# Residual share of groups 4 and 5 on GpSimd and VectorE, and merged rotation products

### Which function is being tuned?

```python
def _L0_attn_ref(u, a_params, B_w, C_w, D):
    lambdas = _cayley_circulant_eigenvalues(a_params, n)   # |lambda| = 1
    Bu = jnp.einsum('bsd,nd->bsn', u, B_w)
    def step(h, bu_t):
        Wh = ifft(lambdas * fft(h)).real
        return Wh + bu_t, Wh + bu_t
    _, hs = scan(step, h0, swapaxes(Bu, 0, 1))
    return einsum('sbn,dn->bsd', hs, C_w) + D * u

x = layernorm(x + attn(x))
# router: softmax over 8 experts, top 2; a shared expert and 2 of 8 routed ones, 128 -> 256 -> 128, exact GELU
x = layernorm(x + shared(x) + sum of the two experts, weighted by their probabilities)
```

### Which lines change?

`FRONT` goes from 6 to 4, so that groups 4 and 5 leave out the skip matmul and take the product by GpSimd and the sum by VectorE, as the later groups do. The wait of `from_state` on these sums is rewritten for the new bounds. The two state products lie in two neighbouring PSUM banks of one tensor, and one VectorE instruction over 1024 columns multiplies both with the cosine and sine; the turn after the scan is one instruction of 1024 columns as well. `rotated` so has three pieces instead of five.

```diff
@@ -78,7 +78,7 @@
 EPS = 1e-5
 TAB = 4 + 8 * 2
 LAG = 6
-FRONT = LAG
+FRONT = 4
 DW, BATCH = 8, 4
 SIZES = [BATCH] * (FULL // BATCH) + [FULL % BATCH] * (FULL % BATCH > 0)
 SIZES += [2] * (REST // 2) + [1] * (REST % 2)
@@ -193,11 +193,15 @@
         def sems(name, n):
             return [sem(f"{name}{i}") for i in range(n)]
 
-        bank = [ctx.enter_context(nc.psum_tensor(f"bank{i}", [P, 512], F32)) for i in range(8)]
-        ps_xT, ps_x1T, ps_b1, ps_b2, ps_r, ps_misc, ps_sh, ps_sy = bank
+        def ps(name, banks):
+            return ctx.enter_context(nc.psum_tensor(name, [P, banks * 512], F32))
+
+        states = ps("states", 2)
+        ps_xT, ps_x1T, ps_r, ps_misc, ps_sh, ps_sy = (ps(f"bank{i}", 1) for i in range(6))
+        ps_b1, ps_b2 = (states[:, i * 512:(i + 1) * 512] for i in range(2))
         ps_lg = ps_misc[:, 0:PT * E]
         ps_rank = ps_misc[:, PT * E:PT * E + (PT + 1) * NB]
-        ps_t, ps_h, ps_y = (ps_x1T, ps_xT), (bank[2:4], bank[4:6]), bank[6:8]
+        ps_t, ps_h, ps_y = (ps_x1T, ps_xT), ((ps_b1, ps_b2), (ps_r, ps_misc)), (ps_sh, ps_sy)
 
         cst = sb("cst", [P, where["from_turned"][1]])
         rtab = sb("rtab", [P, where["grid"][1]])
@@ -240,8 +244,8 @@
         uT = [sb(f"uT{i}", [P, GT]) for i in range(3)]
         scan = sb("scan", [P, 3 * GT])
         z1, z2, run = (scan[:, i * GT:(i + 1) * GT] for i in range(3))
-        hc = [sb(f"hc{i}", [P, GT]) for i in range(2)]
-        hs = [sb(f"hs{i}", [P, GT]) for i in range(2)]
+        hcs = [sb(f"hcs{i}", [P, 2, GT]) for i in range(2)]
+        hc, hs = ([hcs[i][:, k, :] for i in range(2)] for k in range(2))
         pay = sb("pay", [P, NT + 1, ROW])
         x1T = sb("x1T", [P, T + P])
         hsb = [sb(f"hsb{i}", [P, HB, 2 * P]) for i in range(2)]
@@ -365,7 +369,7 @@
 
         def r_reader(g):
 
-            return {2: 1, 3: 2, 5: 3}.get(g, g if g > 5 else 0)
+            return {2: 1, 3: 2, 5: 3}.get(g, 0)
 
         def row(n):
 
@@ -518,10 +522,8 @@
                 if g == 0:
                     pe.wait_ge(set_act, 4)
                     pe.wait_ge(set_pool, 5)
-                if g > FRONT:
-                    pe.wait_ge(pre_sb, g - FRONT)
-                else:
-                    reused(pe, x1_sb, r_reader(g))
+                reused(pe, x1_sb, r_reader(g))
+                reused(pe, pre_sb, g - FRONT if g > FRONT + 1 else 0)
                 ps_r = r_bank(g)
                 for t in range(TPG):
                     c = slice(t * P, (t + 1) * P)
@@ -1061,13 +1063,12 @@
                 n *= 2
             assert links[0] == TAB
 
-            cos2 = power[:, 0, :].unsqueeze(1).to_broadcast([P, SPG, SEQ])
-            sin2 = power[:, 1, :].unsqueeze(1).to_broadcast([P, SPG, SEQ])
+            turns = power[:, :, :].unsqueeze(2).to_broadcast([P, 2, SPG, SEQ])
             per_e = [P, PT, E]
             per_bin = [P, PT, NB]
 
-            def seqs(a):
-                return a.rearrange("p (s t) -> p s t", s=SPG)
+            def both(a):
+                return a.rearrange("p (k s t) -> p k s t", k=2, s=SPG)
 
             def in_turns(*chains):
                 chains = list(chains)
@@ -1078,9 +1079,7 @@
 
             def rotated(g):
                 dve.wait_ge(b_ps, g + 1)
-                TT(seqs(z1), seqs(ps_b1[:, :]), cos2, ALU.mult)
-                yield
-                TT(seqs(z2), seqs(ps_b2[:, :]), sin2, ALU.mult).then_inc(z_sb, 1)
+                TT(both(scan[:, 0:2 * GT]), both(states[:, :]), turns, ALU.mult).then_inc(z_sb, 1)
                 yield
                 dve.wait_ge(z_sb, g + 1)
                 for q in range(SPG):
@@ -1090,9 +1089,8 @@
                 yield
                 dve.wait_ge(run_sb, g + 1)
                 reused(dve, r_ps, g - 1)
-                TT(seqs(hc[g % 2][:, :]), seqs(run), cos2, ALU.mult)
-                yield
-                TT(seqs(hs[g % 2][:, :]), seqs(run), sin2, ALU.mult).then_inc(rot_sb, 1)
+                run2 = run.rearrange("p (s t) -> p s t", s=SPG).unsqueeze(1).to_broadcast([P, 2, SPG, SEQ])
+                TT(hcs[g % 2][:, :, :].rearrange("p k (s t) -> p k s t", s=SPG), run2, turns, ALU.mult).then_inc(rot_sb, 1)
                 yield
 
             def moments(g):
```

### Where does the old version spend its time?

How to read it: one execution, slowest core, us unless ns; L and a number is a source line. 1 busy time by engine, 2 the same in 40 slices (tenths; PEclk the granted TensorE clock), 3 DMA queues, 4 the chain that set the end, 5 groups by cost and what they waited for, 6 DMA issues and landing times.

```text
span 339.9 us, 9063 instructions
## 1 busy us (share of the span) xinstructions
PE 324.4 (95%) x2558; PEld 298.4 (88%) x2558; DVE 259.2 (76%) x993; ACT 194.0 (57%) x546; POOL 214.1 (63%) x242
## 2 busy tenths in 40 slices
PE   4999999999999999999999999999999999999990
PEld 3577888899888899899998999999999999999990
DVE  4898998998989899877668666566656645878782
ACT  2223564548565354758455577777785666666650
POOL 3112124666776767267776477787887777677776
PEclk9999999999999999999999999999999999999996
DMA  6939973322221111012289989999863114766311
GB/s 166 313 115 326 317 240 103 119 98 98 81 82 50 51 68 66 3 49 99 101 265 269 303 273 322 305 303 286 259 178 119 53 53 117 190 188 195 97 41 39
DMA packets 42146, 54.38 MB, mean 160 GB/s; under 512 B 5434, under 2 KB 29844, under 8 KB 42100
## 3 DMA queue, kind: packets, MB, share of 16 engines
q1 hardware_dynamic: 35316, 36.80, 37.1%
q0 software_dynamic: 6416, 16.88, 14.1%
q10 hardware_dynamic: 368, 0.13, 0.1%
HBM read 33.28 MB, written 20.50 MB: 158 GB/s over the span
## 4 chain that ended last, share of the span: by engine, by line
PE 86%; DVE 7%; POOL 2%; issue 2%; ACT 1%; DMA 1%; ACTq 0%; POOLq 0%
PE bank L773 21%; PE bank L749 20%; PE bank L609 9%; PE bank L592 8%; PE bank L610 4%; PE bank L513 3%; PE bank L556 3%; PE bank L514 3%; PE bank L529 3%; PE bank L528 3%; PE bank L541 2%; PE bank L504 1%; PE bank L731 1%; DVE scan L1088 1%; DVE st L1109 1%
## 5 line engine op out<-in xcount | busy, mean ns | idle before, releaser
L1017 ACT ACTIVATE hid<-bank,wb 128x128 f32<-128x128 f32 x256 | 73.3, 369 | 24.0 <-PE bank L749 20.4
L773 PE MATMUL bank<-w2all,hid 128*128 (+1 forms) x620 | 82.6, 276 | 0.2
L850 POOL DMA_INDIRECT slot_rows<-pay,sidx x64 | 66.5, 1039 | 20.3 <-issue 18.0
L773 PEld LDWEIGHTS bank<-w2all,hid 128*128 128x128 f32 x620 | 75.5, 192 | 1.5 <-issue 1.3
L872 POOL DMA_INDIRECT out_dram<-pay x64 | 64.3, 1004 | 18.0 <-issue 15.2
L749 PE MATMUL bank<-x1T,wb 128*128 128x128 f32 x512 | 67.8, 275 | 0.0
L749 PEld LDWEIGHTS bank<-x1T,wb 128*128 128x128 f32 x512 | 62.2, 192 | 0.2 <-issue 0.2
L841 POOL TENSOR_TENSOR rstd<-ve,half 128x4 f32<-128x4 f32 x16 | 17.5, 1095 | 59.1 <-DVE nm L1120 59.1
L609 PE MATMUL bank<-s,hsb 128*128 128x128 f32 x256 | 40.1, 279 | 0.0
L1476 DVE SCALAR_TENSOR_TENSOR pay<-bank,pay 128x128 f32<-128x128 f32 (+1 forms) x51 | 17.8, 348 | 24.2 <-PE bank L773 22.3
L609 PEld LDWEIGHTS bank<-s,hsb 128*128 128x128 f32 x256 | 34.9, 191 | 1.2 <-issue 0.3
(11 more groups left out here) (201 smaller groups left out, 618.1 us busy)
## 6 DMA issues: line engine op xcount, KB each, us to landing
wb<-pair_weights SPq DMA_DIRECT2D x64, 258.0 KB, 4.0
pay<-slot_rows SPq DMA_DIRECT2D x37, 136.0 KB, 3.6
xg<-in_L_attn_u_dram SPq DMA_DIRECT2D x16, 256.0 KB, 3.5
pair_weights<-wall SPq DMA_DIRECT2D x2, 903.0 KB, 8.1
pair_weights<-wall SPq DMA_DIRECT2D x2, 774.0 KB, 10.6
pair_weights<-wall SPq DMA_DIRECT2D x2, 645.0 KB, 8.9
pair_weights<-wall SPq DMA_DIRECT2D x2, 516.0 KB, 7.7
wall<-in_L_ffn_rw_dram SPq DMA_DIRECT2D x8, 128.0 KB
```

The costliest lines, as they stand in the source:

```text
L773: last = mm(ps_y[v][:, k * P:(k + 1) * P], hid[v][:, k, b, :], w, start=b == 0, stop=b == HB - 1)
L850: pool.indirect_dma_start(rows_d, bass.IndirectOffsetOnAxis(ap=sidx[:, t:t + 1], axis=0), row(t).bitcast(I32), None).then_inc(scattered if ...
L1017: last = act.activation(hid[v][:, k, b, :], ps_h[v][k][:, b * P:(b + 1) * P], ACT.Gelu, bias=w[:, HID + b:HID + b + 1])
```

### What were the times without the change?

| | |
|---|---|
| median of 3 runs | 341.33 us (341.01 to 341.84) |
| the profiled execution's own time | 341.73 us |
| its span | 339.9 us |
| TensorE matmul busy | 324.4 us, 95% |
| VectorE busy | 259.2 us, 76% |
| ScalarE busy | 194.0 us, 57% |
| GpSimd busy | 214.1 us, 63% |
| granted TensorE clock, mean | 0.991 |
| last chain, shares | PE 86%, DVE 7%, POOL 2%, issue 2% |

### What did the forecast say?

TensorE was taken to set the pace from about 31 us on. 341.3 us plus 2.2 for the odd steps from 7 and 0.2 for the stretch with step 5 gave 343.7 us, range 341.2 to 345.0 us.

### Faster or slower?

The kernel now needs 1.5% more time.

The change made the kernel slower. Its median is 346.12 us (344.63 to 348.91, 4 runs) against 341.58 us (341.01 to 342.30, 4 runs), a ratio of 1.0152 with a 95% interval of 1.0108 to 1.0196. The runs after the change spread over 4.3 us, those before over 1.3 us.

A forecast was written before the change was run, and what follows sets the result against it.

The forecast's parts named there:

- Odd steps: Steps 7, 9, 11, 13, 15: L1167 falls behind the merged turn, TensorE loses about 0.45 us each, 2.2 us in all.
- Removed matmuls: Groups 4 and 5: eight skip matmuls gone, each holding TensorE 0.22 us, 1.8 us in all, on the path.
- Steps 5 and 6: Input copy and normalised-row delays together eat the 1.8 us of removed matmuls; the stretch is counted as +0.2 us.
- delay of 1.1 us of the input copy for group 6: Step 5: the late routing step also delays the input copy TensorE needs for group 6, about 1.1 us.
- one of 0.7 us of group 4's normalised rows: Group 4: the added VectorE sums delay its normalised rows by 0.7 us.
- The way to the other side: Slack absorbs the late L1167 and the removed matmuls come through whole: 339.5 us; chance of faster by over 0.3% 0.08.

### Why the prediction had the direction right and the size wrong

The forecast was 343.7 us, at most 345.0; the median is 346.12 us, 1.5% slower than before by the ratio, and 4.5 us above the median before where 2.4 had been forecast. The change is slow for two reasons of about the same size, which the runs separate. One is that group 4's own share moved from TensorE to GpSimd and VectorE, which delays a copy on ScalarE that TensorE waits for. With groups 4 and 5 moved and nothing merged the kernel was 0.8% slower than before (ratio 1.0083, interval 1.0054 to 1.0113). With only group 5 moved, the pairs merged, and the routing step put back ahead of the turn, the cost was gone (1.0010, 0.9988 to 1.0032). The other reason is the order of VectorE's pieces: with the pairs merged and no group moved the kernel was 0.6% slower (1.0056, 1.0040 to 1.0072). Multiplied, 1.0083 and 1.0056 give 1.0139, inside the interval of the whole change, 1.0108 to 1.0196.

**Odd steps, right.** The prediction said that a routing step ahead of the exponent would fall behind the merged turn, and that TensorE would lose 0.45 us in each of five odd steps, waiting for a GELU. Steps 7, 9, 11 and 13 each became 0.46 us longer, and the stretch with the fifth, step 15, 0.4 us. With one empty piece in VectorE's alternation that put the routing step back, the eight steps from 7 to 14, which hold four of the odd ones, went back from 82.0 to 80.3 us. With no instruction merged or moved, but the routing step put behind both turns, they took 82.8 us and the kernel's median was 3.7 us higher.

**Removed matmuls, right in size and worthless.** The prediction credited the eight skip matmuls of groups 4 and 5 with 0.22 us each, 1.8 us. They are gone, but none of it shows: TensorE, when through early, waits for ScalarE.

**Steps 5 and 6, mis-sized: this step failed.** The prediction counted these two steps as +0.2 us. It set a delay of 1.1 us of the input copy for group 6 and one of 0.7 us of group 4's normalised rows, by the added sum, against the 1.8 us of removed matmuls; by these terms the sum is 0.0, and no term stands for the 0.2. Measured, the two steps are 2.2 us longer, and 1.7 us longer with the routing step put back. The delay of the input copy was real, as TensorE waited 1.10 us for it and had not waited there before, but it is not what ends the stretch. That is ScalarE's copy of group 3's turned rows. It stands in ScalarE's own order behind the normalisation of group 4, and that waits for group 4's moments. Counted from the start of step 5 it came 2.23 us later than before, and with the routing step put back 1.75 us.

In the run with the routing step put back the trace shows what made it late. GpSimd's product for group 5 holds one of VectorE's routing steps for 0.3 us, and VectorE comes to group 4's sum 0.47 us later than it came to the moments before. The sum puts 0.71 us in front of the moments. GpSimd's inverse root takes 1.21 instead of 1.05 us, and ScalarE normalises from SBUF in 1.65 us instead of from PSUM in 1.51 us; no run isolates these two. TensorE waited 2.4 us for the copy. The prediction priced the sum, but neither the pieces that come with it nor the copy queued behind: it weighed the delay against TensorE's work and not against the queue in which the needed copy stands. In the kernel before TensorE already waited 0.3 us for that copy, so time freed on TensorE in front of it could not count, and every delay of it did. With GpSimd's two products made but not used, and no sum, these two steps were 0.8 us longer and the whole kernel could not be told from the one before (1.0009, 0.9989 to 1.0029), so the products are a part of the delay and not most of it. No run takes group 4's sum away by itself; its 0.71 us are read from the trace.

**The clock, not foreseen.** In some executions the longer waits are followed by a lower clock of TensorE. In the profiled one TensorE waited 0.78 us up to 41.63 us and 1.10 us up to 44.28 us, and then its granted clock fell. The waits:

```profile
41.63 1.06 PE L558 MATMUL bank<-rw,x1T 128*128 128x8 f32 x8 [0.78 <-ACT x1T L923]
...
44.28 1.45 PE L517 MATMUL states<-uT,g1T 128*128 128x512 f32 x2 [1.10 <-ACT uT L919]
```

The clock (stretch, its length, TensorE's busy time and instructions, clock, DMA share, GB/s):

```profile
44.00:45.00 1.00, 0.72 (x2) 0.98 1.10 363
45.00:46.00 1.00, 1.00 (x2) 0.50 1.10 340
46.00:47.00 1.00, 1.00 (x2) 0.50 1.10 316
47.00:48.00 1.00, 1.00 (x3) 0.50 1.14 277
48.00:49.00 1.00, 1.00 (x7) 0.82 1.10 367
```

That is the lower level, 1.2 instead of 2.4 GHz. The Trainium skill, "TensorE: Matmul & The Clock Gate", section "Part 1: The HAM clock gate", says that the gate knows two states only and sets them by how busy the engine has been; the two levels agree with the trace. Three kernels had both groups moved, this one among them. Of their 15 runs five took over 347 us, with mean clocks of 0.975 to 0.985; the other ten took 343.7 to 345.1 us with 0.988 to 0.994. Of the 34 runs of the four experiments with at most group 5 moved none took over 346.72 us or had a clock below 0.989. What a low clock costs differs. With both groups moved and nothing merged, an execution of 348.35 us had half the clock for about 10 us: steps 5 and 6 took 23.5 us and step 7 1.2 us more than before. In the profiled execution of the change it cost less. TensorE would have waited for ScalarE's copy anyway; the slow matmuls only delayed a GELU, behind which the normalisation of group 4 began some 0.5 us after its inputs were there (an estimate: they were there at 49.07 us, it began at 49.59 us). So the clock explains a part of the spread of the runs, and in this kernel it is not shown to be the larger part. What decides in one execution whether the clock falls was not tested: with a wait of 2.4 us it stayed up in one profiled run.

**A late landing, left open.** In the profiled execution GpSimd waited 6.3 us for the last scattered rows instead of 4.6, and TensorE 1.8 us for the gathered ones, which is the 1.7 us of the expert phase. Six other kernels of this study with the same transfers had between 0.5 us less and 0.7 us more there than the kernel before, one execution each, so it is not shown to belong to the change. It is 1.7 of the 5.4 us between the two profiled executions.

**The way to the other side, refuted.** The prediction's strongest other case had the late step absorbed and 1.8 us gained, 339.5 us. No run with both groups moved took less than 343.66 us.

### What carries over to other kernels?

Work taken off the pacing engine counts only if that engine does not wait right behind it: look for its next wait, follow it back through every queue, and count the new instructions in that chain, those that merely stand ahead of the needed one included. Two instructions made one also make two pieces one wherever chains alternate, and what had slipped in between comes later by a whole piece; here one empty `yield` repaired that. A pacing engine that waits more than before can also lose its clock, as 5 of the 15 runs here did, so judge such a change by several runs and their clocks, not by one.

### What was not expected of the hardware?

VectorE instructions with two SBUF inputs were held while GpSimd ran its product of 512 columns from SBUF. A routing step of 0.21 us took 1.01 us and ended 80 ns behind GpSimd's product, and two scans that otherwise take 1.26 us took 2.17 us. The product next to it with one input in PSUM took its usual 0.68 us. The Trainium skill, "SBUF — State Buffer", section "SBUF: two separate sides", calls the shared port pair an exclusive lock held for the whole instruction, against VectorE instructions with two SBUF inputs; the trace agrees, with 41.06 against 40.98 us for the two ends. It does not agree for GpSimd's inverse root over 4 columns, which reads SBUF too: in the kernel before it ran from 47.20 to 48.25 us, and two VectorE instructions with two SBUF inputs that began at 47.45 and 47.58 us took their usual 0.22 and 0.21 us.

One VectorE product of 1024 columns over two neighbouring PSUM banks takes 1.22 us, against 0.69 us for 512 columns, so merging saves only some 0.06 us a pair against two in a row. ScalarE's four normalisations take 0.14 us more from SBUF than from PSUM.
